# A two-stage graph network on one core: where a register is read, and in which order TensorE's and ScalarE's steps stand

## The chip, the cores and the metric

The kernel runs on one core of a Trainium2 chip. The metric is the device time of one execution in microseconds (us), lower is better. Every time below comes from the runs of the kernel before, from one profiled execution of it, or from its trace.

## The reference

Two message-passing layers over a graph of 6250 nodes and 106250 edges, sorted by destination. The first is attention, the second an equivariant convolution whose weights a small network works out for each edge. All data are float32.

```python
h = relu(layernorm(x))
# attention, 8 heads of 32: per edge q[dst] * k[src], softmax over the edges of one dst
sim  = einsum('hed,hed->eh', q[:, dst], k[:, src]) / sqrt(32)
p    = exp(sim - segment_max(sim, dst)[dst])
x    = x + segment_sum(p / segment_sum(p, dst)[dst] * v[:, src], dst) @ Wo.T + bo

h = relu(layernorm(x))
# convolution: 64 scalars and 64 vectors of 3 a node
y0, y1 = h0 @ lin1_w0, h1 @ lin1_w1                 # gathered by src below
w    = silu(edge_attr_8 @ fc_w1) @ fc_w2            # edge network, 8 -> 64 -> 256
mid0 = w_a * y0[src] * ea0
mid1 = w_b * (y1[src] * ea1).sum(axes) / sqrt(3)
mid2 = (w_c * y0[src]) * ea1                        # for each axis
mid3 = (w_d * ea0) * y1[src]                        # for each axis
agg  = segment_sum([mid0, mid1, mid2, mid3], dst)
out  = x + c_s * (h @ sc_w) + c_x * (agg @ lin2_w)
```

## The kernel before

The edges are cut into 832 tiles of 128. Two loops take almost all of the time.

**Attention** (`attention_edges`) goes over 104 chunks of 8 tiles. GpSimd gathers k and v rows of a chunk by eight indirect DMAs (L707) into one of four buffers, and may refill a buffer when the messages made from it are done (`S.msg`). VectorE's step c (`chunk`, L816) holds, in this order: on an odd chunk `join` of a node tile, `multiply` and `add_up` of half 0 (L732, L737), `multiply` of half 1, the forward scan of the chunk before (`run`, L753), on an even chunk `normalise` (L779, L783) and on an odd one `node_gain` (L805, L807), then `sums` twice for chunk c-2 (L774), the backward scan (`spread`, L759), `add_up` of half 1 and the two `messages` of chunk c-1 (L765). `sums(c, h)` begins with `v.value_load` (L771): it reads the number of the half's first node from memory into a register, waits for TensorE's turned sums, and adds a window of 40 nodes at that address to the accumulator. The window's position is known only at run time, which is why there is a read. ScalarE's step (L926) has, for chunk c-1, the selection matrix in two halves `far` (L872) and its `near` (L878), then `weigh` (L882, L886), the exponentials for which the messages wait. On an odd chunk `rectify` (two table loads, L907 and L908) and `copy_turned` (L917) of a node tile stand between them; `copy_turned` waits for TensorE's transposes L1037, which stand behind the queries L969.

**The convolution** (`convolution_edges`) goes over 208 steps of 4 tiles, and every fourth step also finishes a node tile. GpSimd gathers y rows by four indirect DMAs a step (L1818) into one of four buffers; it may refill the buffer of step g when the last message of step g-4 is done. For step g:

- VectorE (L1900): `project` (L1844), `weigh_places` (L1849), `wide_messages` (L1858, which waits for the edge weights), `dot_axes` (L1871), `plain_messages` (L1865), `dot_third` (L1875), `last_message` (L1879, which releases `S.msg`), and then `add(g-1)`, which begins with the read of a register (L1883) and adds to the accumulator (L1887, L1889, L1891). In a step with a node tile VectorE waits for the tile's products (`S.out`, L1913) before `add`, and `finish` (L1897) ends the step.
- ScalarE (L1965): `take` of a node tile (L1961 to L1963), `project_others(g)` (L1935), `select(g+1)` (L1945 to L1954), `silu(g+2)` (L1927).
- TensorE (L2033): `sums(g-1)` (L2015, L2019, which wait for the last message), on a node tile `finish` (L2029), `weights(g+1)` (L2003), `hidden(g+2)` (L1994, the edge network's first product; it waits for the edge scalars and for `silu(g+1)`, since there is one `ps_h` buffer).

Nothing plans the order: each engine runs its queue as it is written, and semaphores alone hold it back. The step of TensorE is

```python
if exists(g - 1, STEPS):
    sums(g - 1, ...)
if n is not None:
    finish(n, (j - 1) % 2)
if exists(g + 1, STEPS):
    weights(g + 1, (j + 1) % 2)
if exists(g + 2, STEPS):
    hidden(g + 2, ...)
```

Each loop writes its first steps out one by one (`walk`, L1414) and runs four steps to a turn after that. In what follows a round is four steps of the convolution with one node tile.

Of the kernel before, what the change touches and what calls it, by code (L numbers as in the profile page):

```python
# [27 lines left out]
LAST_NODE = N_NODES + 16  # L28
# [6 lines left out]
TILES = 8  # L35
# [6 lines left out]
HALF = TILES // 2  # L42
# [520 lines left out]
def attention_edges(nc, a, K, acc, kv_table, q_table, y_table, skip_table, dst_rows, win_rows, s_turn, S, N):  # L563
# [18 lines left out]
    with ExitStack() as ctx:  # L582
# [131 lines left out]
        def _(v):  # L714
# [14 lines left out]
            def multiply(c, h, r):  # L729

                v.wait_ge(S.q, 2 * c + h + 1)
                v.tensor_tensor(prod[:, h, :, :].rearrange("p (a t) f -> p a t f", a=2), pairs(kv[:, r, :, 0:EMBED], h),  # L732
                                ps_q[h][:, :, :].rearrange("p (a t) f -> p a t f", a=2), ALU.mult).then_inc(S.mul, 1)
# [33 lines left out]
                                p[:, t, :].unsqueeze(3).to_broadcast([P, HALF, HEADS, HDIM]),  # L767
                                ALU.mult).then_inc(S.msg, 1)

            def sums(c, h):  # L770
                n0 = v.value_load(K.first[0:1, bass.ds(c * TILES + h * HALF, 1)], min_val=0, max_val=LAST_NODE)  # L771
                v.wait_ge(S.agg, c + 1)
                v.wait_ge(S.sum, 2 * c + h)
                v.tensor_tensor(acc[0:ROWS, :, bass.ds(n0, W)], acc[0:ROWS, :, bass.ds(n0, W)],  # L774
                                turned[:, :, h * SPAN:h * SPAN + W], ALU.add).then_inc(S.sum, 1)
# [40 lines left out]
            def chunk(c, j, i):  # L816
                r, now, past, older = j % R, exists(c), exists(c - 1), exists(c - 2)
                k = i + j // R
                one, two = tile(c, j, i, 0), tile(c, j, i, 1)
                if two:  # L820
                    join(*two)
                if now:
                    v.wait_ge(S.kv[r], 16 * TILES * (k + 1))
                    multiply(c, 0, r)
                    add_up(c, 0, r)
                    if r == 0:
                        wrap_first(c)
                    multiply(c, 1, r)
                if past:
                    run(c - 1, (j - 1) % R, i + (j - 1) // R)  # L830
                if one:
                    normalise(one[0])
                if two:
                    node_gain(two[0])
                if older:
                    sums(c - 2, 0)
                    sums(c - 2, 1)
                if past:
                    spread(c - 1, (j - 1) % R)
                if now:  # L840
                    add_up(c, 1, r)
                if past:
                    messages(c - 1, 0, (j - 1) % R, (j - 1) % 2)
                    messages(c - 1, 1, (j - 1) % R, (j - 1) % 2)
                if two:
                    residual(two[0], two[1])
                if now and r == R - 1:
                    wrap_last(c)
# [4 lines left out]
        def _(act):  # L853
# [14 lines left out]
            def far(c, u, h):  # L868
                if exists(c - 2):
                    act.wait_ge(S.part, 2 * (c - 1))  # L870
                for t in range(h * HALF, (h + 1) * HALF):
                    ins = act.activation(sel[:, u, t, :], K.iota[:, 0:SPAN], ACT.Square, scale=-1.0,  # L872
                                         bias=K.dst_rel[:, bass.ds(c * TILES + t, 1)])
                ins.then_inc(S.far, 1)

            def near(c, u):
                act.wait_ge(S.far, 2 * c + 2)
                act.activation(sel[:, u, :, :], sel[:, u, :, :], ACT.Relu, scale=-1.0, bias=1.0).then_inc(S.sel, 1)  # L878
# [47 lines left out]
            def chunk(c, j, i):  # L926
                one, two = tile(c, j, i, 0), tile(c, j, i, 1)
                if one:
                    fetch(one[0], c)
                if exists(c - 1):  # L930
                    far(c - 1, (j - 1) % 2, 0)
                if exists(c - 2):
                    keep(c - 2)
                if two:
                    rectify(two[0], two[1])
                if exists(c - 1):
                    far(c - 1, (j - 1) % 2, 1)
                if two:
                    copy_turned(two[0])
                if exists(c - 1):  # L940
                    near(c - 1, (j - 1) % 2)
                    weigh(c - 1, (j - 1) % 2)
                if one:
                    copy_mean(one[0])
                if two:
                    take(*two)
                if exists(c + 2):
                    select_turned(c + 2, (j + 2) % R, i + (j + 2) // R)
# [763 lines left out]
def convolution_edges(nc, a, K, acc, y_table, skip_table, s_turn, S):  # L1712
# [18 lines left out]
    with ExitStack() as ctx:  # L1731
# [95 lines left out]
        def _(v):  # L1827
# [51 lines left out]
                v.tensor_tensor(msg[:, u, :, EMBED:EMBED + MUL], ps_w[u][:, :, P + MUL:EMBED], dot[:, :, :],  # L1879
                                ALU.mult).then_inc(S.msg, 1)  # L1880

            def add(g, u):
                n0 = v.value_load(K.first[0:1, bass.ds(g * TS, 1)], min_val=0, max_val=LAST_NODE)  # L1883
                nodes = bass.ds(n0, W)
                v.wait_ge(S.agg, g + 1)
                v.wait_ge(S.sum, 3 * g)
                v.tensor_tensor(acc[:, 0:2, nodes], acc[:, 0:2, nodes],  # L1887
                                ps_a[u][:, 4 * W:6 * W].rearrange("p (k w) -> p k w", w=W), ALU.add).then_inc(S.sum, 1)
                v.tensor_tensor(acc[MUL:P, 2:5, nodes], acc[MUL:P, 2:5, nodes],  # L1889
                                ps_a[u][MUL:P, W:4 * W].rearrange("p (k w) -> p k w", w=W), ALU.add).then_inc(S.sum, 1)  # L1890
                v.tensor_tensor(acc[0:MUL, 2, nodes], acc[0:MUL, 2, nodes], ps_a[u][0:MUL, 0:W],  # L1891
                                ALU.add).then_inc(S.sum, 1)
# [7 lines left out]
            def step(g, j, i):  # L1900

                n = tile(g, j, i)
                r, now, past = j % U, exists(g, STEPS), exists(g - 1, STEPS)
                if now:
                    project(g, r, i + j // U)
                    weigh_places(g, r)
                    wide_messages(g, r)
                    dot_axes(g, r % 2)
                    plain_messages(r)
                    dot_third(g, r % 2)  # L1910
                    last_message(g, r % 2)
                if n is not None:
                    v.wait_ge(S.out, n + 1)  # L1913
                if past:
                    add(g - 1, (j - 1) % 2)
                if n is not None:
                    finish(n, (j - 1) % 2)

# [69 lines left out]
        def _(pe):  # L1988
# [43 lines left out]

            def step(g, j, i):  # L2033
                n = tile(g, j, i)
                if exists(g - 1, STEPS):
                    sums(g - 1, (j - 1) % U, tile(g - 2, j - 2, i) if isinstance(g, int) else i - AHEAD if j == 2 else None)
                if n is not None:
                    finish(n, (j - 1) % 2)
                if exists(g + 1, STEPS):
                    weights(g + 1, (j + 1) % 2)  # L2040
                if exists(g + 2, STEPS):
                    hidden(g + 2, (j + 2) % U, i + (j + 2) // U)

            pe.wait_ge(S.inputs, 48)
            pe.wait_ge(S.weights, 5)
# [398 lines left out]
```

## Time and profile before

| | us |
|---|---|
| median of 3 runs (2628.66 to 2632.78) | 2632.52 |
| the profiled execution | 2629.91 |
| its span, first to last instruction | 2628.1 |
| attention loop, by the trace about | 180 to 1375 |
| convolution loop, by the trace about | 1430 to 2628 |
| VectorE busy over the span | 2035.0 |
| TensorE busy over the span | 2143.4 |
| GpSimd busy over the span | 1627.2 |
| ScalarE busy over the span | 1631.5 |

L1883 is line 1883 of the kernel. A fp32 matmul shows as two records or more. In a timeline "[0.98 <-DVE msg_c L1879]" says that the engine was idle for 0.98 us before the row and what ended it; "<-issue" is idle time in which nothing that the view shows was waited for.

### The profile page before, as it was taken

To read this page: it belongs to the slowest core of one execution; us is meant where nothing else is said; L and a number is where in the kernel's file an instruction comes from. 1 tells how busy PE (TensorE), PEld (TensorE's weight loads), DVE (VectorE), ACT (ScalarE), POOL (GpSimd) and SP (SyncE) were. 2 spreads that over 40 slices of the span, in tenths; PEclk is the share of its full clock that TensorE was granted. 3 is DMA by queue.
4 is the path that set the end of the run, shared out by engine and by line. 5 is a ranking of instruction groups with operands and counts; after the bars stand their busy time and mean duration, and the time that the engine had idled before them with its cause. 6 is when DMAs were issued, how large, how long until landed. Compare 5 with 4: busy or idle time off the path is not lost. (4 is left out here: it accounts for less than half of the span.)

```text
span 2628.1 us, 57225 instructions
## 1 busy us (share of the span) xinstructions
PE 2143.4 (82%) x13263; PEld 1604.0 (61%) x13263; DVE 2035.0 (77%) x3897; ACT 1631.5 (62%) x5487; POOL 1627.2 (62%) x1673
## 2 busy tenths in 40 slices
PE   6966777777777777777773989999999999999997
PEld 3534455555545555555542777777777777787776
DVE  5547888888888888888873888778777878768785
ACT  2334466655566666656655777777767767667674
POOL 0137776666666666666621777767666667667672
PEclk9987999999999999999985999989888989889897
DMA  7558887777777777777732334334333334334332
GB/s 229 187 193 245 241 247 221 230 229 228 229 227 227 227 226 228 230 227 228 228 117 68 108 113 120 108 105 111 108 106 110 107 103 115 101 97 112 108 109 57
DMA packets 251841, 434.40 MB, mean 165 GB/s; under 512 B 75490, under 2 KB 164322, under 8 KB 251654
## 3 DMA queue, kind: packets, MB, share of 16 engines
q0 software_dynamic: 106496, 327.26, 43.5%
q1 hardware_dynamic: 145286, 106.48, 13.2%
q8 instruction: 21, 0.34, 0.1%
q14 instruction: 38, 0.31, 0.0%
HBM read 387.01 MB, written 46.55 MB: 165 GB/s over the span
## 5 line engine op out<-in xcount | busy, mean ns | idle before, releaser
L1818 POOL DMA_INDIRECT y_c<-y_table,idx_c x832 | 810.6, 974 | 436.6 <-issue 249.4
L707 POOL DMA_INDIRECT kv_f<-kv_table,idx_f x832 | 788.4, 948 | 387.2 <-issue 233.8
L2015 PE MATMUL ps_c_c<-sel_c,msg_c 128*128 128x144 f32 x1664 | 431.5, 343 | 91.8 <-DVE msg_c L1879 90.9
L2019 PEld LDWEIGHTS ps_c_c<-sel_c,msg_c 128*128 128x128 f32 x3328 | 479.9, 204 | 0.0
L2019 PE MATMUL ps_c_c<-sel_c,msg_c 128*128 128x36 f32 x3328 | 469.3, 268 | 0.0
L1935 ACT ACTIVATE turns_c<-y_c,ea_c 128x64 f32<-128x64 f32 x1664 | 418.8, 336 | 25.2 <-DMA y_c<-y_table,idx_c 12.1
L1002 PE MATMUL ps_p_f<-msg_f,sel_f 128*64 128x264 f32 x1664 | 359.2, 431 | 57.6 <-DVE msg_f L765 57.6
L2015 PEld LDWEIGHTS ps_c_c<-sel_c,msg_c 128*128 128x128 f32 x1664 | 271.2, 202 | 166.5 <-issue 147.2
L1002 PEld LDWEIGHTS ps_p_f<-msg_f,sel_f 128*64 128x64 f32 x1664 | 200.7, 152 | 197.5 <-DVE msg_f L765 82.6
L732 DVE TENSOR_TENSOR prod_f<-kv_f,ps_q_f 128x1024 f32<-128x1024 f32 x208 | 252.2, 1212 | 14.7 <-DMA kv_f<-kv_table,idx_f 14.5
L2003 PE MATMUL ps_w_c<-fc_c,hid_c 64*128 64x256 f32 x1664 | 257.8, 432 | 0.0
L737 DVE TENSOR_REDUCE score_f<-prod_f 128x32 f32<-128x1024 f32 x208 | 250.2, 1203 | 3.6
L969 PE MATMUL ps_q_f<-qw_f,selT_f 64*128 64x256 f32 x1664 | 230.5, 421 | 26.4 <-DVE attn_sum L725 23.1
L765 DVE TENSOR_TENSOR msg_f<-kv_f,ps_a_f 128x1024 f32<-128x1024 f32 x208 | 243.0, 1206 | 10.9 <-ACT ps_a_f L886 10.7
L1945 ACT ACTIVATE ps_sel_c<-iota,dst_rel 128x36 f32<-128x36 f32 x832 | 193.2, 277 | 71.7 <-DVE sel_c L1849 71.7
L872 ACT ACTIVATE sel_f<-iota,dst_rel 128x64 f32<-128x64 f32 x832 | 218.1, 334 | 0.0
L969 PEld LDWEIGHTS ps_q_f<-qw_f,selT_f 64*128 64x128 f32 x1664 | 166.7, 204 | 63.0 <-DVE attn_sum L725 23.5
L1858 DVE TENSOR_TENSOR msg_c<-ps_w_c,y_c 128x768 f32<-128x768 f32 x208 | 196.2, 943 | 4.2 <-PE ps_w_c L2003 3.4
L1927 ACT ACTIVATE hid_c<-ps_h_c 128x256 f32<-128x256 f32 x208 | 79.7, 383 | 165.1 <-PE ps_h_c L1994 164.9
L1994 PE MATMUL ps_h_c<-es_c,fc_c 128*128 128x256 f32 x416 | 157.3, 462 | 27.3 <-DVE w_fin_c L1835 21.8
L1871 DVE TENSOR_TENSOR dot_c<-turns_c 128x256 f32<-128x256 f32 x208 | 86.5, 416 | 116.3 <-ACT turns_c L1935 116.3
L2003 PEld LDWEIGHTS ps_w_c<-fc_c,hid_c 64*128 64x128 f32 x1664 | 155.2, 201 | 26.4 <-issue 0.9
(134 smaller groups left out, 3083.4 us busy)
## 6 DMA issues: line engine op xcount, KB each, us to landing
rows_f<-dst_rows SPq DMA_DIRECT2D x208, 64.0 KB
qw_f<-q_table SPq DMA_DIRECT2D x208, 64.0 KB
kv_f<-kv_table,idx_f POOLq DMA_INDIRECT x832
y_c<-y_table,idx_c POOLq DMA_INDIRECT x832
kv_table<-pre_o SPq DMA_DIRECT2D x50, 256.0 KB, 2.0
pre_x<-in_x SPq DMA_DIRECT2D x5, 1280.0 KB, 12.5
q_table<-pre_o SPq DMA_DIRECT2D x50, 128.0 KB, 1.9
skip_table<-pre_x SPq DMA_DIRECT2D x5, 1280.0 KB, 5.3
```

Of the source, the lines that this page charges most:

```text
L707: gp.indirect_dma_start(kv[:, r, t, :], None, kv_table, bass.IndirectOffsetOnAxis(ap=idx[:, r, t:t + 1].bitcast(U32), axis=0)).then_inc(S. ...
L732: v.tensor_tensor(prod[:, h, :, :].rearrange("p (a t) f -> p a t f", a=2), pairs(kv[:, r, :, 0:EMBED], h), ps_q[h][:, :, :].rearrange("p ( ...
L737: v.tensor_reduce(pairs(slot(r).rearrange("p (t h) -> p t h", h=HEADS), h), prod[:, h, :, :].rearrange("p (a t) (h d) -> p a t h d", a=2, ...
L765: v.tensor_tensor(msg[:, u, t, HEADS:MSG].rearrange("p t (h d) -> p t h d", d=HDIM), kv[:, r, t, EMBED:2 * EMBED].rearrange("p t (h d) -> ...
L872: ins = act.activation(sel[:, u, t, :], K.iota[:, 0:SPAN], ACT.Square, scale=-1.0, bias=K.dst_rel[:, bass.ds(c * TILES + t, 1)])
L969: mm = pe.matmul(ps_q[h][:, a_ * PAIR + t, :], selT[half, r % 2, tile * P:(tile + 1) * P], qw[half, r, :], start=True, stop=True)
L1002: mm = pe.matmul(ps_p[h * SPAN:(h + 1) * SPAN, 0:MSG], sel[:, u, h * HALF + t, :], msg[:, u, h * HALF + t, :], start=t == 0, stop=t == HAL ...
L1818: gp.indirect_dma_start(y[:, m, t, :], None, y_table, bass.IndirectOffsetOnAxis(ap=idx[:, m // 2, q:q + 1].bitcast(U32), axis=0)).then_inc ...
L1935: ins = act.activation(turns[:, r % 2, t, k, :], y[:, r, t, (1 + k) * MUL:(2 + k) * MUL], ACT.Copy, scale=ea[:, bass.ds(g * TS + t, 1), k: ...
L2003: mm = pe.matmul(ps_w[u][:, 2 * h + t, :], hid[half, u, t * P:(t + 1) * P], fc2[half, :], start=True, stop=True)
L2015: pe.matmul(ps_a[r % 2][:, 0:4 * W], msg[:, r % 2, t, 2 * P:3 * P], at[:, 0:4, :].rearrange("p k w -> p (k w)"), start=t == 0, stop=t == T ...
L2019: mm = pe.matmul(ps_a[r % 2][:, (4 + m) * W:(5 + m) * W], msg[:, r % 2, t, m * P:(m + 1) * P], at[:, 4, :], start=False, stop=t == TS - 1, ...
```

## The change

- VectorE, attention: the two register reads of `sums(c-2, 0)` and `sums(c-2, 1)` become `first_nodes(c-2)`, ahead of `run(c-1)`.
- VectorE, convolution: the register read of `add(g-1)` becomes `first_node(g-1)`, behind `wide_messages(g)` and ahead of `dot_axes(g)`.
- ScalarE, attention: `near(c-1)` goes ahead of `copy_turned`. `weigh` stays behind it.
- TensorE, convolution: `hidden(g+2)` goes from the end of the step to its start, and `weights(g+1)` goes ahead of `finish`.

No instruction is added or taken away, and no wait.

```diff
-            def sums(c, h):
-                n0 = v.value_load(K.first[0:1, bass.ds(c * TILES + h * HALF, 1)], min_val=0, max_val=LAST_NODE)
+            def first_nodes(c):
+                return [v.value_load(K.first[0:1, bass.ds(c * TILES + h * HALF, 1)], min_val=0, max_val=LAST_NODE)
+                        for h in range(2)]
+
+            def sums(c, h, n0):
...
                     multiply(c, 1, r)
+                if older:
+                    n0 = first_nodes(c - 2)
                 if past:
                     run(c - 1, (j - 1) % R, i + (j - 1) // R)
...
                 if older:
-                    sums(c - 2, 0)
-                    sums(c - 2, 1)
+                    sums(c - 2, 0, n0[0])
+                    sums(c - 2, 1, n0[1])
...
                     far(c - 1, (j - 1) % 2, 1)
+                if exists(c - 1):
+                    near(c - 1, (j - 1) % 2)
                 if two:
                     copy_turned(two[0])
                 if exists(c - 1):
-                    near(c - 1, (j - 1) % 2)
                     weigh(c - 1, (j - 1) % 2)
...
-            def add(g, u):
-                n0 = v.value_load(K.first[0:1, bass.ds(g * TS, 1)], min_val=0, max_val=LAST_NODE)
+            def first_node(g):
+                return v.value_load(K.first[0:1, bass.ds(g * TS, 1)], min_val=0, max_val=LAST_NODE)
+
+            def add(g, u, n0):
...
                     wide_messages(g, r)
+                if past:
+                    n0 = first_node(g - 1)
+                if now:
                     dot_axes(g, r % 2)
...
                 if past:
-                    add(g - 1, (j - 1) % 2)
+                    add(g - 1, (j - 1) % 2, n0)
...
                 n = tile(g, j, i)
+                if exists(g + 2, STEPS):
+                    hidden(g + 2, (j + 2) % U, i + (j + 2) // U)
                 if exists(g - 1, STEPS):
                     sums(g - 1, ...)
+                if exists(g + 1, STEPS):
+                    weights(g + 1, (j + 1) % 2)
                 if n is not None:
                     finish(n, (j - 1) % 2)
-                if exists(g + 1, STEPS):
-                    weights(g + 1, (j + 1) % 2)
-                if exists(g + 2, STEPS):
-                    hidden(g + 2, (j + 2) % U, i + (j + 2) // U)
```

## Rows read from the trace of the kernel before

**Rows 1.** Busy time by stretch, columns PE, PEld, DVE, ACT, POOL, clock, DMA, GB/s.

```profile
225.00:1325.00 1100.00, 835.66 (x4939) 558.56 (x4941) 940.07 (x1468) 650.88 (x1769) 745.88 (x788) 0.94 0.79 230
...
1660.70:1747.50 86.80, 78.16 (x579) 64.81 (x578) 70.11 (x165) 65.83 (x270) 62.08 (x65) 1.00 0.40 112
1747.50:1773.40 25.90, 25.22 (x147) 21.71 (x146) 17.82 (x42) 16.23 (x69) 15.33 (x17) 0.74 0.34 94
```

**Rows 2.** Timeline of VectorE in the convolution: start, us, instruction, idle before.

```profile
1995.80 0.43 DVE L1871 TENSOR_TENSOR dot_c<-turns_c 128x256 f32<-128x256 f32 x1 [1.67 <-ACT turns_c L1935]
...
2005.18 0.95 DVE L1858 TENSOR_TENSOR msg_c<-ps_w_c,y_c 128x768 f32<-128x768 f32 x1
...
2007.43 0.42 DVE L1879 TENSOR_TENSOR msg_c<-ps_w_c,dot_c 128x256 f32<-128x256 f32 x1
2008.39 0.23 DVE L1887 TENSOR_TENSOR conv_sum<-conv_sum,ps_c_c 128x72 f32 x1 [0.54 <-issue]
```

**Rows 3.** The load in the register read L1883: min/median/max ns.

```profile
L1883 DVEq TENSOR_LOAD <-first x208: 302/307/358, 1450.5 to 2615.9; - x104
```

**Rows 4.** Waits in the convolution, 1600 to 2400: us in total, times, longest.

```profile
POOL y_c L1818 <- DVE msg_c L1879: 82.8, 47, 4.9
DVE conv_sum L1887 <- issue: 68.2, 130, 0.6
PE ps_c_c L2015 <- DVE msg_c L1879: 62.1, 113, 1.0
```

**Rows 5.** Timeline of TensorE in the convolution, one step with a node tile.

```profile
1993.94 1.14 PE L2029 MATMUL ps_c_c<-w_fin_c,own_c 128*128 128x128 f32 x8
1995.01 1.13 PE L2003 MATMUL ps_w_c<-fc_c,hid_c 64*128 64x256 f32 x8
...
1997.75 0.51 PE L2015 MATMUL ps_c_c<-sel_c,msg_c 128*128 128x144 f32 x2 [0.98 <-DVE msg_c L1879]
...
2000.63 1.13 PE L2003 MATMUL ps_w_c<-fc_c,hid_c 64*128 64x256 f32 x8
2001.69 0.70 PE L1994 MATMUL ps_h_c<-es_c,fc_c 128*128 128x256 f32 x2
```

**Rows 6.** Busy time by stretch of the gathers L1818 alone (POOL busy).

```profile
1450.00:1637.00 187.00, 142.29 (x147) 1.00 0.40 114
1637.00:2587.00 950.00, 650.78 (x671) 0.93 0.39 107
```

**Rows 7.** The chain that ended last, 1460 to 1530: a longest piece.

```profile
1477.40 3.62 DMA y_c<-y_table,idx_c
```

**Rows 8.** Timeline of ScalarE in the convolution, a plain step.

```profile
2007.83 0.39 ACT L1927 ACTIVATE hid_c<-ps_h_c 128x256 f32<-128x256 f32 x1 [0.86 <-PE ps_h_c L1994]
```

**Rows 9.** Timeline of GpSimd in the convolution: one gather.

```profile
2000.93 0.95 POOL L1818 DMA_INDIRECT y_c<-y_table,idx_c  x1 [0.30 <-issue]
```

**Rows 10.** Timeline of VectorE in the attention, an odd chunk.

```profile
811.74 1.21 DVE L732 TENSOR_TENSOR prod_f<-kv_f,ps_q_f 128x1024 f32<-128x1024 f32 x1
...
815.63 0.28 DVE L774 TENSOR_TENSOR attn_sum<-attn_sum,ps_a_f 88x120 f32 x1 [0.67 <-DVE attn_sum L774]
```

**Rows 11.** Waits in the attention, 400 to 1200: us in total, times, longest.

```profile
DVE attn_sum L774 <- issue: 47.2, 73, 0.8
```

**Rows 12.** VectorE's sequencer at the scan's first wait, 810 to 812.6.

```profile
L752 DVEq EVENT_SEMAPHORE  x1: 21/21/21, 810.7 to 810.7; - x1
```

**Rows 13.** Timeline of ScalarE in the attention, two odd chunks.

```profile
793.64 0.38 ACT L917 ACTIVATE hT_f<-ps_n_f 128x256 f32<-128x256 f32 x1 [2.08 <-PE ps_n_f L1037]
793.92 0.62 ACT L878 ACTIVATE sel_f<-sel_f 128x512 f32<-128x512 f32 x1
...
811.44 0.39 ACT L891 ACTIVATE part_sums_f<-ps_p_f 128x264 f32<-128x264 f32 x1 [3.48 <-PE ps_p_f L1002]
```

**Rows 14.** TensorE around a fall of its clock: timeline, then busy time by stretch.

```profile
1859.12 0.51 PE L2015 MATMUL ps_c_c<-sel_c,msg_c 128*128 128x144 f32 x2 [0.99 <-DVE msg_c L1879]
...
1861.40:1875.00 13.60, 13.60 (x56) 11.45 (x55) 9.92 (x22) 6.21 (x27) 9.46 (x10) 0.50 0.41 118
```

## Prediction, made before the changed kernel ran

> **What bounds the kernel now.** I read the busy times first (they stand in the table ahead): no engine is busy for more than 82% of the span, so the shares decide nothing. I went on by stretch. In the attention VectorE leads with 940 of 1100 us. In the convolution TensorE and VectorE lie close together, so I took whole rounds there. A round is 41 VectorE instructions, ten a step and one for the node tile; the stretch with x165 is four rounds in 86.80 us, 21.70 us each. Of that TensorE works 19.54, VectorE 17.53 and ScalarE 16.46. The next round, a part of it at the lower level of TensorE's clock, took 25.90 [rows 1].
>
> Who holds a full-clock round is seen in the timelines. VectorE's last message starts at 2007.43 and its accumulation at 2008.39. Between them 0.54 us are idle, with nothing waited for [rows 2]: that is the register read, 0.307 us for the load alone [rows 3] and, from 0.96 us between the two starts less some 0.2 for the waits behind it, about 0.74 in all. The mean idle time is 68.2/130 = 0.52 us. TensorE in turn waits for the last message in most steps [rows 4]. In the step with a node tile VectorE waits another 1.67 us for ScalarE [rows 2] and TensorE idles 0.98 [rows 5]. So VectorE's queue sets the round, and the read is a part of it.
>
> What limits the gain is GpSimd. It issued 147 gathers in the loop's first 187 us, one per 1.272 us, and 671 in the next 950 us, one per 1.416 [rows 6]. In the first stretch the chain that ended last waits for gathered rows [rows 7]; in the second GpSimd waits for VectorE's messages [rows 4]. A round has 16 gathers: 20.35 us at the first pace, 22.65 at the second (full-clock and slower rounds together).
>
> **Part 1, the read in the convolution.** It goes under `wide_messages`, 0.95 us long [rows 2], and takes 0.74, so I cost it at nothing; if it stood there by itself it would put the 0.52 back. VectorE's round becomes 21.70 - 4 x 0.52 = 19.6 us. Behind the read are queued `dot_axes` and all that follows, and they wait for ScalarE's L1935 anyway.
>
> **Part 2, TensorE's order.** The work of a round is 4 x (2.88 + 1.06 + 0.70) + 1.07 = 19.6 us: the sums from 1997.75 to 2000.63, the weights from there to 2001.69, the hidden product, and the node tile's products from 1993.94 to 1995.01 [rows 5]. The 19.54 of [rows 1] agree. `hidden(g+2)` now stands ahead of the sums and waits for `silu(g+1)`. Today that silu starts at 2007.83, 0.86 us after ScalarE was free for it, because its product came late [rows 8]. With the product early it runs from 2006.97 to 2007.36, and the last message ends only at 2007.85 [rows 2]. So in a plain step most of the moved product runs in time that TensorE spends waiting. In a step with a node tile ScalarE is later, and up to 0.55 us of hold come in front of the sums; that is less than the 0.98 that TensorE idles there now. The weights ahead of the node products make `S.out` 1.06 us later. VectorE waits for it before `add`, with `finish` and the next step queued behind. By rows it is there 4.9 to 5.75 us after VectorE's step began, and VectorE, held 1.67 us by ScalarE, comes to that wait at 5.4: cost 0 to 0.35 us a round. I walked two rounds through with the durations above and 0.15 to 0.2 us for each semaphore. They close at 19.35 and 19.65 us.
>
> **What is late next.** TensorE 19.6 and VectorE 19.6, both under GpSimd's 20.35. The four y buffers part GpSimd from the others by up to four steps, so I take the largest, 20.35. For 671 gathers that is 671 x (1.416 - 1.272) = **96 us**. The ends are 110 us (gathers back to back, 0.95 + 0.30 = 1.25 us each [rows 9]) and 30 us (rounds of 22 us, if the three near-equal engines hold each other up). At the end of the loop GpSimd will be one step ahead and no longer four. Of the 41 us behind the last gather three plain steps go, each (21.70 - 1.67 - 0.47)/4 = 4.9 us with `finish` at 0.47: **14 us** (5 to 18).
>
> **Part 3, the reads in the attention.** Each accumulation has a read in front: 0.67 us of idle before the second [rows 10], 47.2/73 = 0.65 before the first [rows 11]. In their new place the two reads take 2 x 0.74 = 1.48 us in a row, and the scan is queued behind them. The second `multiply` lasts 1.21 us [rows 10]; if the reads began with it, the scan would come some 0.6 us late with the waits between. But the sequencer runs ahead. It was at the scan's first wait at 810.7 [rows 12], while the `multiply` in front of it began at 811.74 [rows 10]. The scan's start at 812.87 leaves it 2.1 us, more than the reads need. So the reads hide, except on every fourth chunk, where a copy that waits for `add_up` stands ahead of the `multiply`; I charge 0.6 there. Between the two accumulations, which wait for each other, 0.13 us stay.
>
> The Trainium skill, "TensorE: Matmul & The Clock Gate", the table at the top, gives VectorE a strict first-in, first-out queue of 8. By that the reads run ahead too, as they do by the row. Without any running ahead the sum would stand 35 us higher.
>
> Per chunk: of 42 even chunks half gain 1.14 us and half 0.54, less a tenth for stretches at the lower clock where the queries end late: 42 x 0.84 x 0.9 = 32 us. In odd chunks ScalarE's chain of two table loads lies close to VectorE's. Of 41 odd chunks of the steady loop it is early in 16 and leaves 1.0 us of gain. In 16 it starts late (the copy at 811.44 waited 3.48 us for matmuls at the lower clock) and leaves 0.1. In 9 `copy_turned` waits, up to 2.08 us, and holds `near` and `weigh` [rows 13]. There the fourth edit counts: `near`, 0.62 us, runs in that wait. The mean is 0.56, times 42 is 23.5 us. The 20 chunks written out before the loop gain 8. Together **63 us**. The upper end is 1.14 for most chunks, 105; the lower end is 25. GpSimd's floor is 8 x 1.25 = 10.0 us a chunk [rows 9] against a new mean of 10.7, so it does not bind here. Where nothing waits, moving `near` costs nothing: `weigh` follows both as before.
>
> **How the numbers follow.** 63 + 96 + 14 = 173 us. From the profiled 2629.9 that leaves 2457, and with the 2.6 us up to the median **2460**. A difference of 0.2%, 5 us, is about what a measurement of this kernel can tell from no change.
>
> **The rivals.**
> 1. *The clock falls go on, and TensorE takes GpSimd's place* (2488, 13%). A round with a fall costs 4.2 us today [rows 1]: for 13.6 us the clock is at 0.50, its lower level of 1.2 GHz, and TensorE is never idle [rows 14]. It then does 6.8 us of work less, and with 19.6 in 20.35 it has 0.75 a round to make up for it. With a fall in every fifth round its round would be 20.9: the 96 become 73, and the end gains 5 less. For it: falls come that often today. Against it: the one shown begins behind 0.99 us of idle and the sums' thin matmuls [rows 14]; that idle shrinks, and the hidden product comes between it and the sums; and the first 187 us, with GpSimd's pace, ran at the full clock [rows 6]. The Trainium skill, same page, "Part 1: The HAM clock gate", says that idleness gates the clock and activity frees it; by that the falls go with the idle, to which the rows point too.
> 2. *The attention gives nothing* (2523, 10%). The two reads delay the scan, or TensorE's queries, which must end before the subtraction, take VectorE's place. The odd chunks speak for it, the even ones against.
> 3. *The convolution keeps its round* (2570, 7%). The wait for silu at the head of TensorE's queue, with sums, weights and products behind it, fills what the read left. For it: three engines within 0.8 us of each other. Against it: the walk above.
> 4. *Slower* (2680, 5%). One mechanism: a ring over two steps, through silu 0.38, hidden product 0.70, sums 2.88, weights 1.06, node products 1.07, `add` and `finish` 1.07, the next step's first two VectorE instructions 1.07, ScalarE's selection 1.57, and about 0.8 for semaphores. That is 10.6 us; with the plain pair, 8.9, a round is 19.5. If L1935 (2.02 us) fell into it twice a round it would be 23.5, with today's falls 24.9, so 2.25 us more than 22.65. Times 52 rounds that is 117 us, less the attention's 63. It decides from a round of about 24 us on. The 19.5 speak against it.
> 5. *The reads cost nothing today*, because another wait would stand in their place: no change, 3%. The sums and the turned sums that `add` waits for end more than 1 us before it, which speaks against.
>
> The forecast has 55%; 7% lie between it and rivals 1 to 3. Faster by over 0.2%: 92%; within: 3%; slower: 5%. The range takes in 96 + 14 with 100 for the attention at the lower end, 2420, and at the upper end rivals 1 and 2 with only 88 us gained in all, 2545.
>
> **What would show it.** In the profile after, L1887 and the first L774 follow what is in front of them at once, the second L774 comes 0.4 us after the first, full-clock rounds last 20.3 to 20.5 us, GpSimd issues a gather per 1.27 us to the end and hardly waits for messages, and fewer stretches lie under the full clock. Wrong would be: rounds over 21 us with TensorE waiting in front of L1994 (rivals 3 and 4), VectorE idle before L1887 for L2029 by more than 0.4 us, the scan L753 idle behind the reads on every chunk (rival 2), or clock falls as frequent as now (rival 1).

## The result, and the profile after

| | before | changed |
|---|---|---|
| median of 4 runs each, us | 2630.59 (2621.26 to 2632.78) | 2417.45 (2415.93 to 2418.61) |
| ratio, with its 95% interval | 1 | 0.9196 (0.9172 to 0.9219) |
| the profiled execution, us | 2629.91 | 2417.16 |
| its span, us | 2628.1 | 2415.3 |

The changed kernel is faster by 213 us, where 173 were forecast. At 2417.45 us it lies 2.5 us under 2420, the low end of the range, so the range did not hold it.

The page of the changed kernel: busy time of the engines, then the granted clock in 40 slices, then the chain that ended last.

```profile
PE 2000.1 (83%) x13263; PEld 1537.2 (64%) x13263; DVE 2024.2 (84%) x3897; ACT 1618.9 (67%) x5487; POOL 1625.7 (67%) x1673
...
PEclk9996899999999999999995899999999999999998
...
POOL 10%; issue 10%; PE 7%; DVE 6%; ACT 6%; DMA 5%; DVEq 1%; ACTq 1%; POOLq 0%; SPq 0%
```

The engines work as long as before, within 1% but for TensorE (2143.4 us before, 2000.1 now): the time that went was idle time, and the lower clock's longer matmuls. By place, the 212.8 us of span divide so: up to the convolution's first gather 104.5 (it issues at 1325.45, not 1429.92), from the first to the last gather 94.7 (1157.7 before, 1063.0 now), behind the last gather 13.7 (40.5 before, 26.8 now). The steps forecast 63, 96 and 14. In the chain that ended last GpSimd has 10% now, where it had 1% before.

**Attention.** Two stretches with the same work, before and then changed: busy time by stretch, with the columns of [rows 1].

```profile
420.00:1340.00 920.00, 697.90 (x4155) 468.74 (x4152) 783.39 (x1254) 555.60 (x1491) 612.63 (x647) 0.94 0.78 228
```
```profile
410.00:1240.00 830.00, 652.03 (x4171) 449.47 (x4172) 781.65 (x1258) 560.62 (x1501) 615.26 (x652) 1.00 0.85 254
```

VectorE does some 1255 instructions and 782 us of work in both, in 920 us before and in 830 now, and the granted clock has risen from 0.94 to 1.00. VectorE's waits in those stretches, before and then changed (us in total, times, longest):

```profile
DVE attn_sum L774 <- issue: 54.4, 84, 0.8
DVE attn_sum L774 <- DVE attn_sum L774: 51.3, 78, 0.7
...
DVE msg_f L765 <- ACT ps_a_f L886: 4.8, 9, 0.6
```
```profile
DVE attn_sum L777 <- DVE attn_sum L777: 8.3, 41, 0.2
DVE ps_s_f L753 <- issue: 6.5, 20, 0.3
DVE moments_f L797 <- DVE stats_f L795: 6.3, 41, 0.2
DVE stats_f L795 <- DVE x_f L793: 5.0, 33, 0.2
```

The idle time ahead of the accumulation, 105.7 us, has become 8.3. The scan L753 now idles 0.3 us on every fourth chunk, 6.5 in all. That the messages L765 wait for ScalarE's exponentials has gone from the list. 105.7 - 8.3 - 6.5 + 4.8 = 95.7 us, and 7.4 more went in the 20 chunks written out before the loop: 103 of the 104.5. This is the balance of all the edits together; which edit gave what is seen in the experiments. GpSimd issues 652 gathers in these 830 us, one per 1.27, where 1.25 is its pace [rows 9], so it is close behind VectorE in the attention too.

The timeline of VectorE, changed, on a chunk with the late scan and on an odd chunk after it:

```profile
773.92 1.22 DVE L732 TENSOR_TENSOR prod_f<-kv_f,ps_q_f 128x1024 f32<-128x1024 f32 x1
775.49 0.69 DVE L753 TENSOR_TENSOR_SCAN ps_s_f<-win_f,ps_s_f 64x256 f32<-64x256 bf16 x1 [0.34 <-issue]
...
785.01 1.21 DVE L732 TENSOR_TENSOR prod_f<-kv_f,ps_q_f 128x1024 f32<-128x1024 f32 x1
786.14 0.68 DVE L753 TENSOR_TENSOR_SCAN ps_s_f<-win_f,ps_s_f 64x256 f32<-64x256 bf16 x1
...
787.22 0.28 DVE L777 TENSOR_TENSOR attn_sum<-attn_sum,ps_a_f 88x120 f32 x1
787.70 0.27 DVE L777 TENSOR_TENSOR attn_sum<-attn_sum,ps_a_f 88x120 f32 x1 [0.20 <-DVE attn_sum L777]
```

On the odd chunk two reads lie between L732 and the scan and cost nothing. The second accumulation starts 0.48 us after the first. ScalarE's timeline on the same odd chunk shows `near` L883 in front of `copy_turned` L922, with no wait at either:

```profile
787.03 1.05 ACT L877 ACTIVATE sel_f<-iota,dst_rel 128x64 f32<-128x64 f32 x4
788.11 0.63 ACT L883 ACTIVATE sel_f<-sel_f 128x512 f32<-128x512 f32 x1
788.64 0.37 ACT L922 ACTIVATE hT_f<-ps_n_f 128x256 f32<-128x256 f32 x1
```

**Convolution.** Four rounds, then the same work again, by stretch; then VectorE's timeline; then the waits from 1600 to 2300, all of the changed kernel.

```profile
1659.50:1741.00 81.50, 75.94 (x577) 66.00 (x576) 70.12 (x165) 64.41 (x269) 62.06 (x64) 1.00 0.43 119
1741.00:1822.00 81.00, 75.42 (x573) 65.45 (x572) 69.31 (x165) 63.60 (x266) 61.51 (x65) 1.00 0.43 119
```
```profile
2000.35 0.94 DVE L1864 TENSOR_TENSOR msg_c<-ps_w_c,y_c 128x768 f32<-128x768 f32 x1
2001.47 0.43 DVE L1877 TENSOR_TENSOR dot_c<-turns_c 128x256 f32<-128x256 f32 x1 [0.17 <-ACT turns_c L1946]
...
2002.86 0.42 DVE L1885 TENSOR_TENSOR msg_c<-ps_w_c,dot_c 128x256 f32<-128x256 f32 x1
2003.20 0.22 DVE L1895 TENSOR_TENSOR conv_sum<-conv_sum,ps_c_c 128x72 f32 x1
```
```profile
POOL y_c L1824 <- issue: 157.8, 518, 0.3
ACT turns_c L1946 <- DMA y_c<-y_table,idx_c: 101.1, 102, 1.6
PEld ps_h_c L2005 <- ACT hid_c L1938: 93.3, 138, 1.3
PE ps_h_c L2005 <- ACT hid_c L1938: 46.5, 94, 0.9
...
POOL y_c L1824 <- DVE msg_c L1885: 4.9, 16, 0.3
```

The stretches of 165 VectorE instructions lasted 86.80 us in [rows 1], and 81.5 and 81.0 here. The accumulation L1895 starts 0.34 us after the last message, not 0.96 as in [rows 2]. GpSimd waits 4.9 us for messages, not 82.8 [rows 4]; what is left in front of its gathers is the 0.3 us of each issue [rows 9]. The others now wait for its rows (L1946). Two waits are new in this stretch: ScalarE's for the rows, and TensorE's for `silu` L1938 at its queue's head. The last is listed twice, for weight loads and for matmuls, which wait for the same thing; the two don't add up.

### The profile page after: what moved, and what is told of

It reads as the page before. It is cut to its first block and busy times, and to the rows that moved or that the text cites. A ratio compares the mean times of both kernels' runs of the same rounds, so it can differ in the third digit from the quotient of the medians.

```text
span 2415.3 us, 57271 instructions
## 1 busy us (share of the span) xinstructions
PE 2000.1 (83%) x13263; PEld 1537.2 (64%) x13263; DVE 2024.2 (84%) x3897; ACT 1618.9 (67%) x5487; POOL 1625.7 (67%) x1673
## 5 line engine op out<-in xcount | busy, mean ns | idle before, releaser
L1824 POOL DMA_INDIRECT y_c<-y_table,idx_c x832 | 810.9, 975 | 335.9 <-issue 237.9
L1946 ACT ACTIVATE turns_c<-y_c,ea_c 128x64 f32<-128x64 f32 x1664 | 419.9, 335 | 156.1 <-DMA y_c<-y_table,idx_c 154.1
L2030 PEld LDWEIGHTS ps_c_c<-sel_c,msg_c 128*128 128x128 f32 x3328 | 449.4, 192 | 0.0
L2030 PE MATMUL ps_c_c<-sel_c,msg_c 128*128 128x36 f32 x3328 | 444.1, 258 | 0.0
L2026 PE MATMUL ps_c_c<-sel_c,msg_c 128*128 128x144 f32 x1664 | 398.9, 322 | 4.2 <-DVE msg_c L1885 4.1
L1008 PE MATMUL ps_p_f<-msg_f,sel_f 128*64 128x264 f32 x1664 | 337.5, 406 | 40.6 <-DVE msg_f L765 40.6
L1008 PEld LDWEIGHTS ps_p_f<-msg_f,sel_f 128*64 128x64 f32 x1664 | 190.2, 141 | 164.3 <-DVE msg_f L765 64.5
L2026 PEld LDWEIGHTS ps_c_c<-sel_c,msg_c 128*128 128x128 f32 x1664 | 266.1, 192 | 28.7 <-issue 15.3
L732 DVE TENSOR_TENSOR prod_f<-kv_f,ps_q_f 128x1024 f32<-128x1024 f32 x208 | 252.1, 1212 | 15.5 <-DMA kv_f<-kv_table,idx_f 15.4
L765 DVE TENSOR_TENSOR msg_f<-kv_f,ps_a_f 128x1024 f32<-128x1024 f32 x208 | 242.8, 1205 | 7.9 <-ACT ps_a_f L891 7.8
L2014 PE MATMUL ps_w_c<-fc_c,hid_c 64*128 64x256 f32 x1664 | 238.8, 406 | 0.0
L975 PE MATMUL ps_q_f<-qw_f,selT_f 64*128 64x256 f32 x1664 | 216.3, 401 | 26.5 <-DVE attn_sum L725 23.1
L975 PEld LDWEIGHTS ps_q_f<-qw_f,selT_f 64*128 64x128 f32 x1664 | 157.3, 193 | 59.1 <-DVE attn_sum L725 23.5
L988 PE MATMUL ps_s_f<-ident,score_f 128*64 128x128 f32 x312 | 51.4, 273 | 150.2 <-DVE score_f L737 122.0
L2005 PEld LDWEIGHTS ps_h_c<-es_c,fc_c 128*128 128x128 f32 x416 | 62.7, 190 | 168.0 <-ACT hid_c L1938 140.4
L2014 PEld LDWEIGHTS ps_w_c<-fc_c,hid_c 64*128 64x128 f32 x1664 | 144.7, 188 | 20.0 <-issue 1.3
```

The lines of the kernel that those rows point to most:

```text
L765: v.tensor_tensor(msg[:, u, t, HEADS:MSG].rearrange("p t (h d) -> p t h d", d=HDIM), kv[:, r, t, EMBED:2 * EMBED].rearrange("p t (h d) -> ...
L975: mm = pe.matmul(ps_q[h][:, a_ * PAIR + t, :], selT[half, r % 2, tile * P:(tile + 1) * P], qw[half, r, :], start=True, stop=True)
L1008: mm = pe.matmul(ps_p[h * SPAN:(h + 1) * SPAN, 0:MSG], sel[:, u, h * HALF + t, :], msg[:, u, h * HALF + t, :], start=t == 0, stop=t == HAL ...
L1824: gp.indirect_dma_start(y[:, m, t, :], None, y_table, bass.IndirectOffsetOnAxis(ap=idx[:, m // 2, q:q + 1].bitcast(U32), axis=0)).then_inc ...
L1946: ins = act.activation(turns[:, r % 2, t, k, :], y[:, r, t, (1 + k) * MUL:(2 + k) * MUL], ACT.Copy, scale=ea[:, bass.ds(g * TS + t, 1), k: ...
L2005: pe.matmul(ps_h[:, 0:2 * P], fc1[:, :], es[:, r, :], start=True, stop=True).then_inc(S.hid, 1)
```

## The experiments

Every ratio is to the kernel before, run on the same chip. An edit is shown against the changed kernel where it says so, otherwise against the kernel before.

**The reads and the orders, apart.** Reads only: both moved reads, ScalarE and TensorE as before. Orders only: `near` and TensorE's three steps moved, the reads as before.

```diff
 # reads only, against the kernel before
+                if older:
+                    n0 = first_nodes(c - 2)
...
+                if past:
+                    n0 = first_node(g - 1)
```

> Both loops' register reads moved, ScalarE's and TensorE's order as before. Theory (the reads are the gain, and GpSimd's gathers bound the convolution afterwards): within 10 us of the changed kernel's 2417, rounds of 20.3 to 20.5 us, attention chunks 10.96 (even) and 9.5 to 9.7 us (odd). Rival (TensorE's order is what lets the convolution reach GpSimd's pace): rounds stay over 21 us, 2450 to 2490.

> Only ScalarE's near and TensorE's order moved, the reads in their old place. Theory: VectorE still sets both loops, so rounds of 21.2 to 21.7 us and 2610 to 2632 us in all; the 0.6 us of near shows only on the few odd chunks in which the transposes come late (5 us in all). Rival (the orders also keep the clock up): falls of the clock go from the convolution and the time is 2560 to 2590.

The reads alone give 2429.67 us, ratio 0.9224 (0.9181 to 0.9268); the orders alone 2592.95, 0.987 (0.9822 to 0.9917). Orders only, the convolution: four rounds by stretch, then waits from 1600 to 2400:

```profile
1655.30:1742.10 86.80, 78.25 (x578) 65.47 (x577) 70.10 (x165) 64.56 (x269) 63.90 (x67) 1.00 0.41 115
```
```profile
DVE conv_sum L1888 <- issue: 77.3, 147, 0.6
```

Reads only came out 12 us above the changed kernel, where within 10 was expected; orders only went the way of the rival in its expectation, 3 us above that rival's range. In orders only a round is 21.70 us, as the full-clock rounds before, and the read stands in it with 77.3/147 = 0.53 us. What TensorE's order did alone is to end the falls of the clock: 9 in the convolution before, none here, and the mean round goes from 22.67 to 21.71 us. The reads alone end them too. So this gain, 0.96 us a round, is in each of the two edits and is had once. It is one reason why the parts (204 and 34 us by the ratios, 238) don't add up to the whole, 213; `near`, below, works the other way, as it gives nothing until the reads are moved.

**Each read alone.**

> Only the attention's two reads moved. Theory: the attention ends 90 to 105 us earlier, as in the changed kernel, and the convolution keeps its rounds of 21.70 us: 2525 to 2540. My forecast had 63 us for this part, with odd chunks held by ScalarE on half of them: 2567 if the order of near was what freed them.

> Only the convolution's read moved. Theory: 105 to 112 us less, 2520, with rounds of 20.4 us and no falls of the clock between the loop's first steps and its end. Rival (TensorE's order is needed too): rounds over 21 us, 2560 or more.

The attention's reads alone give 2552.76, ratio 0.9686 (0.9656 to 0.9716); the convolution's 2511.81, 0.9537 (0.9511 to 0.9564). 83 and 122 us make 205, and both reads together gave 204: the two loops are independent. With the convolution untouched its full-clock rounds stay at 21.71 us, and with 7 falls the mean is 22.91; with its read moved alone they are 20.17 on average, with none. In the two profiles with only the reads moved in the attention, it ends 78 and 81 us earlier (the convolution's first gather at 1352.28 and 1348.85), where 90 to 105 was expected and the changed kernel has 104.5: the rest needs another edit.

**The changed kernel again.** A second profile of it, for the size of what varies.

> The changed kernel once more, beside the next ones: 2415 to 2420 us.

2417.37 us, ratio 0.918 (0.9154 to 0.9207), rounds of 20.40 us.

**`near` put back** behind `copy_turned`, all else as changed.

```diff
 # against the changed kernel
-                if exists(c - 1):
-                    near(c - 1, (j - 1) % 2)
                 if two:
                     copy_turned(two[0])
                 if exists(c - 1):
+                    near(c - 1, (j - 1) % 2)
                     weigh(c - 1, (j - 1) % 2)
```

> The changed kernel with near behind copy_turned again. Theory (near is worth some 24 us, in odd chunks, once the reads are moved: odd chunks 10.1 us instead of 9.5, with clock falls back between 400 and 1270 us): 2437 to 2445. My forecast had 0.6 us on 9 odd chunks of 41, 5 us: 2423.

2445.26 us, ratio 0.9267 (0.9227 to 0.9307): `near` is worth 28 us by the medians, 27 by the spans. Two more kernels on record differ by `near` alone, reads only (2429.67) and the one with TensorE's order put back, below (2408.61): 21 us, or 22 by the ratios. VectorE's waits in the attention, 410 to 1240, with `near` back:

```profile
DVE msg_f L765 <- ACT ps_a_f L891: 17.5, 11, 1.7
```

In 11 odd chunks the messages wait 1.6 us for the exponentials; in the others the exponentials end at 6.90 or 6.99 us after the chunk's start instead of 6.67. Such a chunk lasts 9.66 or 9.69 us instead of 9.56 or 9.49: 17.5 + 30 x 0.15 = 22 us, of 23.3 between the two kernels' steady loops. So with the reads gone VectorE waits for the exponentials, which cost it 4.8 us before. The reads-only kernel has the same (17.8, 11 times). Its ScalarE in one of these chunks, then that chunk and a like one at the full clock by stretch:

```profile
733.31 1.05 ACT L877 ACTIVATE sel_f<-iota,dst_rel 128x64 f32<-128x64 f32 x4
736.31 0.38 ACT L922 ACTIVATE hT_f<-ps_n_f 128x256 f32<-128x256 f32 x1 [1.95 <-PE ps_n_f L1042]
736.59 0.62 ACT L883 ACTIVATE sel_f<-sel_f 128x512 f32<-128x512 f32 x1
```
```profile
728.91:740.20 11.29, 8.39 (x48) 5.95 (x48) 9.27 (x17) 7.99 (x19) 7.39 (x8) 0.85 0.88 252
...
686.22:695.88 9.66, 6.84 (x48) 4.92 (x48) 9.27 (x16) 7.99 (x19) 7.40 (x8) 1.00 0.81 247
```

A fall of the clock to 0.50, its level of 1.2 GHz, lies on the queries. The transposes behind them come late, `copy_turned` waits 1.95 us, and `near` stands behind it: the chunk costs 1.63 us more. In the changed kernel there are 9 falls in the attention, all within the first 20 chunks or past 1250 us; with `near` behind and the reads moved there are 17 to 20. The changed kernel's steady loop has none, against eleven here. Why `near` ends them isn't shown.

**The two reads split**, to take away the late scan: one read behind `add_up(c, 0)`, the other behind the second `multiply`.

```diff
 # against the changed kernel
                     add_up(c, 0, r)
+                if older:
+                    n0 = [first_node(c - 2, 0)]
+                if now:
                     if r == 0:
                         wrap_first(c)
                     multiply(c, 1, r)
                 if older:
-                    n0 = first_nodes(c - 2)
+                    n0.append(first_node(c - 2, 1))
```

> The changed kernel with the attention's first read ahead of the second multiply and only the second behind it. Theory (two reads in a row, 1.48 us, delay the scan on every fourth chunk, where it starts at 4.13 instead of 3.73 us; one read hides under one instruction): those chunks 10.9 us instead of 11.27, 8 to 10 us faster, 2408. Rival: the saved time is lost elsewhere in the step, for instance to clock falls that come back as the length of four chunks changes: 2417 to 2440.

2418.96 us, ratio 0.918 (0.915 to 0.9211), the same as the changed kernel. The scan comes 0.40 us earlier on every fourth chunk, and these chunks last 10.86 us instead of 11.27, which should be 8 us. But six odd chunks of the steady loop now have a fall of the clock and last 10.9 us instead of 9.5. Its waits from 410 to 1240:

```profile
DVE msg_f L765 <- ACT ps_a_f L893: 7.3, 6, 1.3
```

0.4 us less in one chunk of four made a loop without falls into one with six, and they took the gain. The counts repeat from kernel to kernel with the attention's edits. From chunk 20 to 101 there are none in five of the six profiles with the changed kernel's attention and two in the sixth, 11 or 12 in the three with the reads moved and `near` behind, and six in both with split reads.

**TensorE's order put back**, with the reads and `near` as changed; then only `weights` ahead of `finish` put back, `hidden` still first.

```diff
 # order back, against the changed kernel
-                if exists(g + 2, STEPS):
-                    hidden(g + 2, (j + 2) % U, i + (j + 2) // U)
                 if exists(g - 1, STEPS):
                     sums(g - 1, ...)
-                if exists(g + 1, STEPS):
-                    weights(g + 1, (j + 1) % 2)
                 if n is not None:
                     finish(n, (j - 1) % 2)
+                if exists(g + 1, STEPS):
+                    weights(g + 1, (j + 1) % 2)
+                if exists(g + 2, STEPS):
+                    hidden(g + 2, (j + 2) % U, i + (j + 2) // U)
```

> The changed kernel with TensorE's order in the convolution put back. The runs with the reads alone had rounds of 20.17 to 20.19 us, the changed kernel 20.39. Theory (the new order costs a little once the read is out of the way, since the hidden product now waits for silu ahead of the sums): 9 to 10 us faster than the changed kernel, 2408. Rival (20.39 against 20.17 is noise, or comes of another phase): within 3 us of it.

> The changed kernel with the node tile's products ahead of the weights again, so of TensorE's order only the hidden product is moved. The whole order costs 8.8 us against the old one. If the hidden product at the head of the queue is what costs (gathered rows waited for by ScalarE ahead of silu, and sums queued behind that): 2416 to 2418, no better than the changed kernel. If the later node products cost: 2408.

With the old order 2408.61 us, ratio 0.9141 (0.9116 to 0.9167), and rounds of 20.21 us on average instead of 20.39: the new order costs 9 us (by the ratios 8 between the two kernels with split reads, 11 between those with `near` behind). With `hidden` first and the node products as before 2418.83, 0.9197 (0.9165 to 0.923), as the changed kernel. So it is moving `hidden` that costs, and moving `weights` costs nothing. The order-back kernel: four rounds by stretch, and waits from 1600 to 2300:

```profile
1660.00:1740.40 80.40, 77.47 (x573) 64.13 (x572) 69.99 (x165) 65.77 (x270) 60.90 (x65) 1.00 0.43 121
```
```profile
ACT hid_c L1938 <- PE ps_h_c L2005: 83.6, 132, 1.0
...
DVE dot_c L1877 <- ACT turns_c L1946: 54.3, 104, 1.2
```

Here ScalarE waits for the hidden product again, and its wait for gathered rows over the whole loop is 35.4 us, 61 times, where the changed kernel has 154.1, 147 times. ScalarE's queue has `silu(g+2)` behind the products with the gathered rows of step g. When the rows are late, `silu` is late; in the new order `hidden` waits for it, and the sums, weights and node products stand behind it.

These waits are real, but they are not where the 9 us lie. In neither kernel does GpSimd pause for more than 0.31 us between two gathers of the convolution, so it never stands waiting for the others, and both kernels end 27 us behind the last gather. From the first gather to the last go 1063.0 us in the changed kernel and 1054.6 with the order back. The difference, 8.4, is in the gathers' own busy time. Their group on the two pages, changed and then order back:

```profile
L1824 POOL DMA_INDIRECT y_c<-y_table,idx_c x832 | 810.9, 975 | 335.9 <-issue 237.9
```
```profile
L1824 POOL DMA_INDIRECT y_c<-y_table,idx_c x832 | 802.4, 964 | 336.4 <-issue 234.0
```

A gather takes 0.95 us, or up to 1.30 when VectorE's `dot_third` (L1881, L1875 before) runs beside it at certain places. One of these in the changed kernel, GpSimd and then VectorE:

```profile
1914.85 0.95 POOL L1824 DMA_INDIRECT y_c<-y_table,idx_c  x1 [0.30 <-DMA idx_c<-in_src_line]
1916.10 1.29 POOL L1824 DMA_INDIRECT y_c<-y_table,idx_c  x1 [0.30 <-issue]
```
```profile
1916.16 0.41 DVE L1881 TENSOR_TENSOR dot_c<-dot_c,turns_c 128x256 f32<-128x256 f32 x1
```

The loop's first gather apart, 118 gathers take over 1.0 us in the changed kernel and 78 with the order back, and every one of them overlaps an L1881. So it is in all fourteen profiles. Nearly every L1881 overlaps a gather in either kernel (206 of 208); what counts is when. Over the fourteen profiles, of 844 gathers in which L1881 began 0.1 to 0.6 us after the gather none took over 1.0 us, and of 530 in which it began 0.75 us or more after it all did. `dot_axes` L1877, with as many elements, lengthens none that it overlaps alone. With the convolution's read moved and four gathers a step, the gathers are busy for 810.9 to 812.2 us in the five profiles with `hidden` first, and for 799.9 to 802.4 in the four with the old order. So the order of TensorE's steps costs by where in a gather L1881 falls. How it shifts the one against the other, and why the overlap lengthens a gather, no run separates.

**GpSimd's share**, three gathers a step instead of four; the fourth tile's rows stay those of its buffer's first filling, and the waits that count landed rows follow. In both orders of TensorE.

```diff
 # against the changed kernel
-                    for t in range(TS):
+                    for t in range(TS if isinstance(i, int) else TS - 1):
```

> The changed kernel with three gathers a step in the convolution instead of four after the first round (the fourth tile's rows are then those of the first round, so the output is not the reference's). Theory (GpSimd's 16 gathers set the round of 20.39 us): with 12 the round falls to what the other engines need, 19.1 to 19.7 us by the walk of my forecast, and 2375 to 2385 us in all. Rival (the other engines hold each other up at 20.4): the round stays over 20.2 us.

> The same three gathers a step (output not the reference's either), with TensorE's order put back as in e10. It shows which order is the better one where GpSimd is out of the way. By my forecast the new order needs 19.35 to 19.65 us a round and the old one as much as VectorE and ScalarE, 19.6: within 0.3 us of each other. If the old order idles for TensorE's late products it stays at 20 or more.

The new order gives 2347.77 us, ratio 0.8928 (0.889 to 0.8965); the old 2376.66, 0.9037 (0.9 to 0.9075). The new order by stretch (four rounds), then the old; then GpSimd's wait, 1600 to 2300, in the new:

```profile
1662.00:1738.60 76.60, 75.52 (x577) 66.10 (x577) 68.37 (x164) 64.59 (x269) 45.86 (x49) 1.00 0.35 100
```
```profile
1661.00:1740.10 79.10, 77.08 (x579) 64.78 (x577) 69.07 (x165) 65.23 (x269) 45.49 (x49) 1.00 0.34 97
```
```profile
POOL y_c L1824 <- DVE msg_c L1885: 186.0, 134, 2.6
```

With 12 gathers a round the round falls from 20.39 to 19.15 us and TensorE is busy for 98.6% of it: GpSimd had been the bound of the changed kernel's convolution, and TensorE is next, 1.2 us below. The round is as expected; the whole is 27 us under the low end expected, 2375. And here the new order is 0.63 us a round better than the old (19.78), 29 us in all, where the two were expected within 0.3 us a round: the opposite sign of the comparison with four gathers.

**Split reads with the old order of TensorE**, the parts that had done best.

> Reads split as in e7 and TensorE's order as in e10. By e10 the order gives 9 us. By e7 the split gives 0.4 us on every fourth chunk and loses as much to clock falls, so 2409 if the falls stay at some 14 in the attention, 2400 if they are as few as in the changed kernel.

2406.26 us, ratio 0.915 (0.9123 to 0.9177). It is the fastest with all of the work, by 11 us under the changed kernel, and no different from the order-back kernel.

## Why the prediction was right, and where it failed

- **The attention, 63 us: wrong, 104.5.** The failed step is the sum over classes of chunks, in it above all the price of `near`. Three sizes in it were too small. *`near`* was counted in the 9 odd chunks where `copy_turned` waited, with 0.6 us each: 5 us. It is worth 21 to 28, in two parts: 0.1 to 0.2 us on every odd chunk, and eleven chunks in which a fall of the clock held ScalarE. *The reads on odd chunks* were to give 18 us, with 25 of 41 chunks held by ScalarE. In reads only these chunks went from 10.88 to 10.09 us, 33 in all, and 11 were held. *The even chunks* went from 11.92 to 10.96, 0.96 each where 0.76 was taken, 40 us instead of 32. (The first 20 chunks gave 7.4 for 8.) With `near` the odd chunks reach 9.52, 1.36 each where 0.56 was taken. The class of held chunks was rightly seen: 10 odd chunks last 11.3 us before and 11 last 11.0 to 11.3 in reads only. That one step of ScalarE, moved, would free them all was missed, and so was that it pays only once the reads are gone: in orders only the odd chunks stay at 10.8 us. Falls of the clock were carried over as if they were fixed; there were 41 in the attention, and there are 9. With 104.5 in place of 63 the sum gives 2629.9 - 214.5 + 2.6 = 2418, which is the time measured. That the upper end given for this term was 105 is luck: it stood for 1.14 us on most chunks, and they gave 0.96 and 1.36.
- **Reads that run ahead: right**, with one size off. They cost nothing on three chunks of four. On the fourth the scan starts 0.40 us later than with one of them ahead of the copy, where 0.6 was charged. The Trainium skill, "TensorE: Matmul & The Clock Gate", the table at the top, was cited for VectorE's in-order queue of 8, and the trace agrees that the queue is filled ahead: two reads in front of the scan leave no idle time (786.14 follows 785.01 at once). No run here shows the depth.
- **The convolution, 96 us: right, 94.7**, and for the reason given, GpSimd's pace. The round came to 20.39 where 20.35 was taken, and 12 gathers a round brought it to 19.15. The last per cent is luck: the pace, 1.272 us a gather, was that of the first 187 us, and behind the first eight rounds it is 1.274 in the changed kernel but 1.262 with the order back, which by the same sum gives 103 us.
- **The tail, 14 us: right, 13.7.**
- **TensorE's order at nothing: wrong both ways.** I had said that its waits hide under the 0.98 us of TensorE's idle time. Where GpSimd binds it costs 9 us, and by a path that the walk didn't hold, as it took a gather's time for fixed: with it, L1881 falls more often where it lengthens a gather. It is worth 29 us where GpSimd doesn't bind, and it ends the falls of the clock in the convolution by itself. The 0 to 0.35 us for `S.out` held: moving `weights` changes nothing.
- **Rival 1 (falls go on) fell**, in the direction I gave. The convolution had 9 falls before and has 1. My reason, that TensorE's idle time shrinks, is only half borne out. Over four full-clock rounds TensorE was busy for 90% before (19.54 of 21.70 us [rows 1]), and is for 93% now. But orders only is at 90% too (78.25 of 86.80) and has no falls. The Trainium skill, "TensorE: Matmul & The Clock Gate", "Part 1: The HAM clock gate", has idleness lower the clock; the changed kernel agrees with it, and orders only shows that the share of idle time alone doesn't decide.
- **Rivals 2 and 3 fell**: the scan doesn't wait on every chunk, and the round didn't stay. Their sign, TensorE waiting ahead of the hidden product, did appear (46.5 us in the matmuls' list, 93.3 in the weight loads'), at a round well under 21 us. **Rivals 4 and 5** had nothing to show; rival 4 was priced too high, since 23.5 and the 0.95 us by which today's falls lengthen a round (22.65 less 21.70) make 24.45 and not 24.9, some 2660 us in all.

Left open: why the falls end. The read alone and TensorE's order alone each ended them in the convolution, and 0.4 us less in a quarter of the chunks brought six back in the attention. The runs show that small shifts in a loop's timing change their number, and that the number repeats; which feature of the timing decides wasn't separated. That `near` lowers their number could be its own effect or that of a shorter odd chunk.

## What to carry to other kernels

Sum the bound engine's idle time by releaser first: it says how much a stall can give at most, and not which edits it takes. Here 105.7 us stood in front of the accumulations; with the reads alone moved some 73 us came of it in the loop, because the exponentials, hardly waited for until then, were next, and one step moved on another engine gave most of the rest. So price the edits together and not one by one. Don't carry events such as clock falls from the old trace into the new one as a fixed rate: they went from 50 to 10 here and were worth up to 1 us a round. When an engine binds that seems to run back to back, look whether its own instructions get longer beside those of others. What an order of steps is worth depends on who binds: the same order cost 9 us behind GpSimd's gathers and gave 29 us without them.

## What the runs showed of the hardware

- A read of a register on VectorE's sequencer costs 0.52 to 0.67 us of the engine's time where semaphore waits stand behind it, and nothing where a vector instruction of about 1 us is in progress ahead of it. Two reads in a row behind a copy that has to wait made the next instruction 0.40 us late.
- GpSimd's indirect gathers of 128 rows don't get below 1.25 us each, 0.95 busy and 0.30 between them; 16 of them make 20.0 us, and the best rounds with all gathers last 20.0 to 20.1. A gather that VectorE's L1881 overlaps can last up to 1.30 us instead of 0.95; in fourteen profiles no gather of the convolution but its first took over 1.0 us without such an overlap.
- Falls of TensorE's clock react to small changes: 41, 17, 9 and 14 of them in the attention of before, reads only, changed, and split reads, each fall of a steady loop with the reads moved worth 1.3 to 1.6 us.
